# Value products of units 0 to 4 in one group, the feed-forward product behind the q and k projection, and the last batch on VectorE and ScalarE

**Profiler page.** How to read it: one execution, slowest core, us unless ns; L and a number is a source line. 1 busy time by engine, 2 the same in 40 slices (tenths; PEclk the granted TensorE clock), 3 DMA queues, 4 the chain that set the end, 5 groups by cost and what they waited for, 6 DMA issues and landing times.

```text
span 238.0 us, 10987 instructions
## 1 busy us (share of the span) xinstructions
PE 199.3 (84%) x4334; PEld 132.8 (56%) x4335; DVE 178.8 (75%) x549; ACT 161.7 (68%) x381; POOL 142.1 (60%) x285
## 2 busy tenths in 40 slices
PE   6359879899999999999899999999999999998410
PEld 3137655566666666666656666666665656764200
DVE  2818835878888888888788888888889998645521
ACT  3830055867787878787778787878787867896330
POOL 7634053442828685959576868686864345556754
PEclk9999999999999999999999999999999999999975
DMA  5397576929393749585849473958585511110001
GB/s 141 145 221 173 161 132 185 242 91 244 108 240 95 183 131 209 165 176 159 180 136 186 154 186 114 215 160 175 158 166 158 106 28 28 27 47 25 21 7 41
DMA packets 48259, 32.83 MB, mean 138 GB/s; under 512 B 4688, under 2 KB 48208, under 8 KB 48208
## 3 DMA queue, kind: packets, MB, share of 16 engines
q1 hardware_dynamic: 48064, 31.93, 54.2%
q10 hardware_dynamic: 144, 0.20, 0.4%
HBM read 17.17 MB, written 14.68 MB: 134 GB/s over the span
## 4 chain that ended last, share of the span: by engine, by line
PE 62%; DVE 14%; issue 6%; POOL 4%; DMA 3%; ACT 3%; SPq 1%; POOLq 0%; DVEq 0%; ACTq 0%
PE pv_bank L962 17%; PE dve_bank L895 10%; DVE query_max L693 8%; PE act_bank L981 6%; PE dve_bank L1023 4%; PE dve_bank L905 4%; PE act_bank L991 4%; PE dve_bank L1005 4%; PE dve_bank L972 3%; DVE ends_max L693 3%; PE act_bank L1014 2%; PE act_bank L1033 2%; PE act_bank L886 2%; DMA k_stat<-image 2%; PE dve_bank L1042 1%
## 5 line engine op out<-in xcount | busy, mean ns | idle before, releaser
L499 ACT ACTIVATE probs<-act_bank 128x512 f32<-128x512 f32 x160 | 88.1, 594 | 24.6 <-PE act_bank L905 24.5
L693 DVE TENSOR_REDUCE query_max<-dve_bank 128x2 f32<-128x512 f32 (+1 forms) x96 | 63.1, 685 | 19.3 <-PE dve_bank L905 19.3
L895 PE MATMUL dve_bank<-k_stat,q_move 48*64 48x256 bf16 (+3 forms) x1024 | 62.6, 246 | 3.5 <-DMA k_stat<-image 1.9
L886 PE MATMUL act_bank<-q_move,k_stat 50*64 50x256 bf16 (+3 forms) x1024 | 59.0, 236 | 1.4 <-issue 1.4
L895 PEld LDWEIGHTS dve_bank<-k_stat,q_move 48*64 48x64 bf16 x1024 | 42.2, 113 | 24.2 <-DVE ends_max L693 6.8
L962 PE MATMUL pv_bank<-probs,v_stat 128*32 128x256 f32 (+3 forms) x1024 | 48.5, 307 | 0.3 <-ACT probs L499 0.2
L693 DVE TENSOR_REDUCE ends_max<-dve_bank 128x8 f32<-128x512 f32 x64 | 42.9, 680 | 6.3 <-PE dve_bank L905 6.3
L905 PE MATMUL dve_bank<-causal_t,identb 64*64 64x256 bf16 (+1 forms) x320 | 43.4, 265 | 0.0
L886 PEld LDWEIGHTS act_bank<-q_move,k_stat 50*64 50x64 bf16 x1024 | 39.8, 108 | 2.8 <-issue 2.0
L905 PE MATMUL act_bank<-causal,identb 64*64 64x256 bf16 (+1 forms) x320 | 41.3, 254 | 0.0
L451 POOL TENSOR_SCALAR rstd<-moments 128x2 f32<-128x2 f32 x32 | 6.2, 193 | 51.8 <-DVE moments L806 31.3
(11 more groups left out here) (92 smaller groups left out, 337.0 us busy)
## 6 DMA issues: line engine op xcount, KB each, us to landing
image<-qk_parts SPq DMA_DIRECT2D x32, 384.0 KB, 4.0
q_move<-image SPq DMA_DIRECT2D x32, 192.0 KB, 4.3
k_stat<-image SPq DMA_DIRECT2D x32, 192.0 KB, 4.1
xt_in<-xt_dram SPq DMA_DIRECT2D x16, 128.0 KB, 4.5
x_in<-x_dram SPq DMA_DIRECT2D x16, 128.0 KB, 2.2
out_dram<-o SPq DMA_DIRECT2D x16, 128.0 KB, 1.9
q_move<-shift SPq DMA_DIRECT2D x64, 4.0 KB
wqkv<-wqkv_dram ACTq DMA_DIRECT2D x1, 192.0 KB, 2.9
```

What stands on the lines that cost most here:

```text
L499: act.activation(probs[u][:, :], act_bank[at % ACT_BANKS][:, :], ACT.Exp, scale=SCALE).then_inc(act_emptied, 1)
L693: dve.tensor_reduce(top, keys, op=ALU.max, axis=AX.X).then_inc(dve_emptied, 1)
L886: pe.matmul(bank[64 * half:64 * half + 64, at:at + TOK - blk * KB], k_stat[slot][rows, head, blk * KB:(blk + 1) * KB], q_move[slot][rows, ...
L895: pe.matmul(bank[64 * half:64 * half + 64, at:at + keys], q_move[slot][rows, head, blk * KB:keys], k_stat[slot][rows, head, 0:keys], start ...
```

**Timings so far.**

| what | value |
|---|---|
| time, median of 3 runs | 239.92 us (236.92 to 241.01) |
| profiled execution, its own time | 239.68 us |
| its span | 238.0 us |
| granted TensorE clock, mean | 0.98 |
| busy: TensorE / VectorE / ScalarE / GpSimd | 199.3 / 178.8 / 161.7 / 142.1 us |
| share of the span | 84% / 75% / 68% / 60% |
| exponentials (ScalarE) | 160 times 594 ns, 88.1 us |
| maxima (VectorE) | 96 times 685 ns and 64 times 680 ns |
| value products (TensorE) | 1024 matmuls, 48.5 us busy |
| chain that ended last | 62% TensorE, 14% VectorE, 6% issue, 4% GpSimd |

**Computes.**

```python
def attn(x, attn_w, attn_b, out_w, out_b):
    qkv = x @ attn_w.T + attn_b                       # (16, 256, 384)
    q, k, v = split(qkv.reshape(b, n, 16, 24).transpose(0, 2, 1, 3), 3, axis=-1)
    scores = einsum('bhki,bhqi->bhkq', k, q) / sqrt(8)
    scores = where(arange(n)[:, None] <= arange(n)[None, :], scores, -10000.0)
    probs = softmax(scores, axis=2)                   # over the keys
    combined = einsum('bhkq,bhkl->bhql', probs, v)
    return combined.transpose(0, 2, 1, 3).reshape(b, n, 128) @ out_w.T + out_b

def ffn(x, rhs):                                      # rhs: (128, 128)
    s_x, s_r = absmax(x, axis=2) / 127, absmax(rhs, axis=0) / 127
    return int8(round(x / s_x)) @ int8(round(rhs / s_r)) * s_x * s_r

x = layernorm(x + attn(x, ...))
x = layernorm(x + ffn(x, rhs))
```

**Change tried.** Value groups 0 and 1 (units 0, 1 and units 2, 3, 4) become one group that is computed behind unit 6. The feed-forward product after unit 3 stands behind the q and k projection. For the last batch the first norm, the residual and the second norm are computed on VectorE with the mean subtracted and the factor multiplied in one step, so GpSimd makes two of four steps for it; its row scales are done in one go; its output is stored from `y`. The second norm of batch 14 is written by ScalarE, and GpSimd takes batch 15's first factors ahead of batch 13's second ones.

```diff
--- before.py
+++ after.py
@@ -98,7 +98,7 @@
     return [(p0 + j, 1, 2 * KB * j) for j in range(4)]
 
 
-PV_GROUPS = [(0, 1), (2, 3, 4), (5, 6), (7, 8, 9)]
+PV_GROUPS = [(0, 1, 2, 3, 4), (5, 6), (7, 8, 9)]
 NPV = len(PV_GROUPS)
 PV_OF_UNIT = {u: n for n, us in enumerate(PV_GROUPS) for u in us}
 
@@ -243,6 +243,7 @@
         qk_loaded = [sem(f"qk_loaded{i}") for i in range(QK_RING)]
         shift_loaded = [sem(f"shift_loaded{s}") for s in range(2)]
         stored = sem("stored")
+        last_out = sem("last_out")
         act_filled = sem("act_filled")
         act_emptied = sem("act_emptied")
         dve_filled = sem("dve_filled")
@@ -360,8 +361,12 @@
             def store(b):
                 if not real(b):
                     return
-                wait(sp, o_made, b)
-                sp.dma_start(out[b].rearrange("(t p) d -> p t d", p=128), o[:, :, :]).then_inc(stored, 16)
+                if b == NBATCH - 1:
+                    sp.wait_ge(last_out, 2)
+                else:
+                    wait(sp, o_made, b)
+                sp.dma_start(out[b].rearrange("(t p) d -> p t d", p=128),
+                             (y if b == NBATCH - 1 else o)[:, :, :]).then_inc(stored, 16)
 
             def phase(b):
                 write_image(b + 3, 1)
@@ -446,25 +451,28 @@
 
                 if not real(b):
                     return
-                t, m = rstd[n], moments[n]
+                at_end = b == NBATCH - 1
+                t, m = rstd[0 if at_end else n], moments[0 if at_end else n]
                 wait(pool, have, b)
                 pool.tensor_scalar(t[:, 0, :], m[:, :, 1], EPS, 1.0, ALU.add, ALU.mult).then_inc(made[1], 1)
                 wait(pool, made, b, 1)
                 pool.tensor_tensor(t[:, 0, :], t[:, 0, :], minus_half[:, :], ALU.pow).then_inc(made[1], 1)
+                if at_end:
+                    return
                 wait(pool, made, b, 2)
                 pool.tensor_tensor(t[:, 1, :], m[:, :, 0], t[:, 0, :], ALU.mult).then_inc(made[1], 1)
                 wait(pool, made, b, 3)
                 pool.tensor_scalar(t[:, 1, :], t[:, 1, :], -1.0, 0.0, ALU.mult, ALU.add).then_inc(made[1], 1)
 
             def add_residual(b):
-                if not real(b):
+                if not real(b) or b == NBATCH - 1:
                     return
                 wait_place(pool, dve_emptied, DVE_AT, ("ffn", b))
                 wait(pool, o_made, b - 1)
                 pool.tensor_tensor(r[:, :, :], ffn[:, :, :], z[b % RING][:, :, :], ALU.add).then_inc(r_made[1], 1)
 
             def norm2(b):
-                if not real(b):
+                if not real(b) or b >= NBATCH - 2:
                     return
                 wait(pool, rstd2_made, b)
                 if real(b - 1):
@@ -478,10 +486,13 @@
 
             def phase(b):
                 split(b + 3, True)
-                norm_factors(b - 2, 0, y_stats, rstd_made)
+                if b < NBATCH + 1:
+                    norm_factors(b - 2, 0, y_stats, rstd_made)
                 add_bias(b - 1)
                 add_residual(b - 3)
                 split(b + 4, False)
+                if b == NBATCH:
+                    norm_factors(NBATCH - 1, 0, y_stats, rstd_made)
                 norm_factors(b - 3, 1, r_stats, rstd2_made)
                 norm2(b - 3)
 
@@ -554,6 +565,15 @@
                 wait(act, max_joined, b, s + 1)
                 wait_place(act, dve_filled, DVE_AT, (f"shift{s}", b - 1))
                 act.activation(query_max[:, s, 1], query_max[:, s, 0], ACT.Copy).then_inc(max_copied[1], 1)
+
+            def late_norm2():
+
+                b = NBATCH - 2
+                wait(act, rstd2_made, b)
+                act.wait_ge(stored, 16 * b)
+                for t in range(TILES):
+                    act.activation(o[:, t, :], r[:, t, :], ACT.Identity, bias=rstd[1][:, 1, t:t + 1],
+                                   scale=rstd[1][:, 0, t:t + 1]).then_inc(o_made[1], 1)
 
             def round_z(b):
                 if not real(b):
@@ -633,6 +653,7 @@
                         round_z(b - 2)
 
             phases(phase, {-2: set_v_columns})
+            late_norm2()
 
 
         @block.vector
@@ -762,6 +783,34 @@
                     for t in range(TILES):
                         dve.bn_aggr(moments[0][:, t, :], stats[0][:, t, :]).then_inc(y_stats[1], 1)
 
+            def last_norm1():
+
+                b = NBATCH - 1
+                wait(dve, rstd_made, b, 2)
+                for t in range(TILES):
+                    dve.tensor_scalar(z[b % RING][:, t, :], y[:, t, :], moments[0][:, t, 0:1], rstd[0][:, 0, t:t + 1],
+                                      ALU.subtract, ALU.mult).then_inc(z_made[1], 1)
+
+            def last_residual():
+
+                b = NBATCH - 1
+                wait_place(dve, dve_emptied, DVE_AT, ("ffn", b))
+                dve.tensor_tensor(xb[:, :, :], ffn[:, :, :], z[b % RING][:, :, :], ALU.add).then_inc(r_made[1], 1)
+                wait(dve, r_made, b)
+                for t in range(TILES):
+                    dve.bn_stats(stats[0][:, t, :], xb[:, t, :]).then_inc(r_stats[1], 1)
+                wait(dve, r_stats, b, 2)
+                for t in range(TILES):
+                    dve.bn_aggr(moments[0][:, t, :], stats[0][:, t, :]).then_inc(r_stats[1], 1)
+
+            def last_norm2():
+
+                b = NBATCH - 1
+                wait(dve, rstd2_made, b, 2)
+                for t in range(TILES):
+                    dve.tensor_scalar(y[:, t, :], xb[:, t, :], moments[0][:, t, 0:1], rstd[0][:, 0, t:t + 1],
+                                      ALU.subtract, ALU.mult).then_inc(last_out, 1)
+
             def scales(b, step):
 
                 if not real(b):
@@ -817,6 +866,8 @@
                         first_sum(b - 2, 1)
                     if u == 2:
                         first_sum(b - 2, 2)
+                        if b - 2 == NBATCH - 1:
+                            last_norm1()
                     if u == 3:
                         make_shift(b + 1, 0)
                         scale_ffn(b - 3)
@@ -824,15 +875,24 @@
                         join_maxima(b + 1, 1)
                     if u == 6:
                         normalise(b - 1, 0)
-                        scales(b - 2, 0)
+                        if b < NBATCH:
+                            scales(b - 2, 0)
                         normalise(b - 1, 1)
+                        if b >= NBATCH:
+                            scales(b - 2, 0)
+                            scales(b - 2, 1)
+                            scales(b - 2, 2)
                     if u == 7:
+                        if b - 3 == NBATCH - 1:
+                            last_residual()
                         second_stats(b - 3, 0)
-                        scales(b - 2, 1)
+                        if b < NBATCH:
+                            scales(b - 2, 1)
                     if u == 8:
                         make_shift(b + 1, 1)
                         second_stats(b - 3, 1)
-                        scales(b - 2, 2)
+                        if b < NBATCH:
+                            scales(b - 2, 2)
                         if -3 < b < 0:
                             second_part(b + 4)
 
@@ -860,6 +920,7 @@
             set_up()
             set_up_sums()
             phases(phase)
+            last_norm2()
 
 
         @block.tensor
@@ -960,7 +1021,7 @@
                 for u, p, blk, at in round_the_tiles(us):
                     col = 32 * (p % 4)
                     last = pe.matmul(pv_bank[col:col + 32, p // 4, blk * KB:TOK], v_stat[b % RING][:, blk, p, :],
-                                     probs[u][:, at:at + TOK - blk * KB], start=(n == 0), stop=(blk == 2),
+                                     probs[u][:, at:at + TOK - blk * KB], start=(u < 2), stop=(blk == 2),
                                      skip_group_check=True)
                 last.then_inc(pv_done[1], 1)
 
@@ -1068,18 +1129,17 @@
                     scores(b, u)
                     if u == 1:
                         project_out(b - 2)
-                        pv(b - 1, 3)
+                        pv(b - 1, 2)
                         turn_zq(b - 3)
                     if u == 3:
                         turn_maxima(b + 1, 0)
-                        feed_forward(b - 3)
                         if b >= 0:
                             project_qk(b + 4, 0)
                             project_qk(b + 4, 1)
-                        pv(b, 0)
+                        feed_forward(b - 3)
                     if u == 6:
                         turn_pv(b - 1)
-                        pv(b, 1)
+                        pv(b, 0)
                         if b == NBATCH:
                             warm_up(4)
                     if u == 8:
@@ -1089,7 +1149,7 @@
                             project_qk(b + 4, 1)
                         turn_heads(b - 1)
                         project_v(b + 1)
-                        pv(b, 2)
+                        pv(b, 1)
```

**Estimate beforehand.** The prediction had TensorE and VectorE holding each other up where the change acts. From 239.9 us it took 5 for the batches and 2 for the drain, giving 232.9 us, range 229.5 to 237.2.

**After the run.** Run time went down by 3.0%.

The changed kernel takes 232.13 us (median of 4 runs, 231.44 to 232.96); beside it the kernel before took 240.01 us (236.92 to 241.01). The ratio is 0.9701, 95% interval 0.9656 to 0.9747. The profiled execution took 231.44 us, with a span of 229.6 us against 238.0 us.

What follows compares the result with a forecast made beforehand.

Steps and rivals of the forecast that it cites:

- The wait ahead of the feed-forward product: After unit 3: TensorE waits 0.84 us (0.70 and a gap); the q and k projection fills it, unit 4's scores 1.4 us earlier.
- The cap by VectorE's idle time: Ahead of unit 4: VectorE can use only its 0.80 us of idle time, then sets the pace to unit 6.
- The cost behind unit 6: Behind unit 6: the moved value group is paid back at about 0.43 us, leaving 0.37 us gained a batch.
- The switch that falls away: Value products behind unit 6: one switch of 0.14 us falls away, so the moved group costs 0.43 instead of 0.57 us.
- Sixteen batches alike: Whole batch loop: 0.37 us saved in each of 16 batches, 5.9 us, counted as 5.
- The drain: Last batch: z about 0.5 us earlier, two GpSimd steps gone (0.5), VectorE operations 0.4, 0.3, 0.4 us shorter; 2 us after overlap.
- The way to a slower kernel: Behind unit 6: 1.2 us without scores drains VectorE and ScalarE, 0.43 us lost each batch, 244.8 us; chance of slower 0.05.

**Why the prediction was right, and which of its steps missed.**

The measured 232.13 us lie 0.8 us below the 232.9 us foretold, and inside its range. It rested on two sums, 5 us from the batches and 2 us from the drain. The main causes are shown. VectorE stood idle 0.64 us in each batch ahead of the maximum of unit 4, since TensorE reached its scores late. The change makes all of that idle time go and shortens the stretch by 0.72 us; behind unit 6 it pays 0.4 us back, so the undisturbed period falls from 11.80 to 11.48 us. Over the nine periods of batches 1 to 10 this is 2.9 us of the 8.4 us between the two spans. The new drain is 3.1 us. By the medians the drain alone takes the time from 239.91 to 236.80 us, and the two moved parts take it from there to 232.13 us.

That the total came so near is in part luck. Without the drain's 3.1 us the spans differ by 5.3 us, close to the 5 us foretold, but only about 2.1 us of it is what the prediction reasoned about: 2.9 us in those nine periods and 0.1 us in the one ahead, less 0.9 us lost in the last batches. The rest is 2.0 us up to batch 0, which the prediction did not count, and 1.1 us of phases that were disturbed in the kernel before.

**The wait ahead of the feed-forward product.** The prediction took it for 0.84 us (the maximum of 0.70 us that frees its bank, and a gap) which the projection would fill. This missed: the profile's waits have TensorE idle 0.2 us there, as it had the scores of unit 3 and the turning of the maxima to do during that maximum. The prediction read a link of the chain as idle time. With the feed-forward product moved alone beside the new drain, in front of the same value products, VectorE's idle time fell only from 0.64 to 0.38 us and the period from 11.80 to 11.54 us (235.11 us, against 236.80 us with the drain alone). So the scores of unit 4 came about 0.8 us earlier (0.26 and 0.57), not 1.4 us: from the turning of the maxima to their first matmul it is 2.34 us before and 1.51 us after. The sum did not suffer, as it had capped the gain by VectorE's idle time, and 0.8 us was still enough to take all of the 0.64 us.

**The cap by VectorE's idle time.** The prediction had VectorE use no more than the 0.80 us that it stood idle. Right in kind: with both parts moved the idle time is gone and VectorE goes from the scaling of the feed-forward product to the maximum without a gap, so TensorE's way had nothing more to give in this stretch. The size was off: 0.80 us is the longest of nine phases, six of which show 0.64 us.

**The cost behind unit 6.** The moved products were to cost 0.43 us a batch where they land, and 0.4 us were measured: VectorE's stretch from unit 4's maximum over the value products went from 5.48 to 5.87 us. The net of 0.37 us a batch was thus close to the measured 0.32 us: the gain was put at 0.80 us and was 0.72 us, the cost at 0.43 us and was 0.39 us, two errors that offset each other in part.

**The switch that falls away.** The prediction spared 0.14 us since the moved products join a group behind unit 6. The size holds; it comes from the place and not from the joining: with the two groups back to back but not joined the kernel took 232.25 us, with the same period of 11.48 us, and the 32 matmuls took 1.22 us against 1.23 us joined. The two pieces add to 1.36 us (0.57 and 0.79) apart and take 1.22 us in a row. The Trainium skill, on the page "Perfetto Trace Analysis", section "Summary: the profiler window per engine type", says that the profiler's end of a TensorE instruction is an estimate. No run here shows a true end. Counted without ends, from the first start of a group to the first start of the next matmul in the timelines, it is 0.57 and 0.80 us in the kernel before and 1.22 us for the joined group.

**Sixteen batches alike.** This missed. The prediction counted the saving for all 16 batches. In the phases without a q and k projection nothing of it is left: from batch 10 to 15 the changed kernel is 0.93 us slower. The kernel before had no idle time ahead of unit 4's maximum there, and the 0.4 us behind unit 6 are paid all the same. Four unjoined groups with the first one back after unit 3 in batches 12 to 15 measured 231.55 us (230.70 to 232.66) against 232.25 us (231.60 to 233.76) with both moved groups always behind unit 6: less by median, but the ranges overlap, so what these batches could give back is not shown.

**What was not counted.** Up to batch 0's reciprocal the changed kernel is 2.0 us ahead. In part this is a stand of TensorE near 47 us, for no shown cause, that was 0.93 us before and 0.31 us after. In part it comes with the moved group: with the new drain and that part alone the kernel reached the same point at 50.99 us, with the new drain and the feed-forward product moved alone at 51.86 us, and neither has such a stand there. So about 0.9 us is the group's, and the prediction had nothing for it.

**The drain.** 2 us were foretold and 3.1 us measured; with the drain alone the kernel took 236.80 us against 239.91 us. The three operations on VectorE and the two steps that GpSimd leaves out were seen. The three take 0.60, 0.42 and 0.60 us where they took 0.88, 0.72 and 0.89 us, so about 0.3 us less each, against 0.4, 0.3 and 0.4 us estimated. From the last statistics of batch 15's first norm the span has 11.6 us to go, where it had 13.8 us, so 2.2 us less. Missed was a further 1.0 us from the order in phase 16, the first phase without scores. The product for batch 15's heads used to stand behind batch 14's z and row maxima, and TensorE waited 1.14 us for it; in the changed kernel it waits 0.18 us. With VectorE's old order of work in that phase put back alone the kernel took 233.22 us, 1.1 us more, and its trace has 0.97 us more from batch 15's reciprocal to the end.

**The way to a slower kernel.** The prediction's rival had VectorE and ScalarE run dry during 1.2 us without scores. Both do so in part: behind unit 6 VectorE waits 0.30 us before the next maximum (nothing before), and ScalarE 0.86 us before the next exponentials (0.33 us before). But VectorE has unit 5's and 6's maxima and the heads to do meanwhile, so the price stays at 0.4 us and is covered by the 0.72 us gained.

**What to carry to other kernels.**

A link "VectorE 0.70 us" in a chain is not 0.70 us of idle time on TensorE: take the idle time from the waits or the timeline, since the engine may have had other work to do until the last moment. When two engines hold each other up through a few buffers, a shorter way on one is worth about the other's idle time in the same stretch and hardly more (0.72 us for 0.64 us here); take that idle time from several periods, and subtract what the moved work costs where it lands. Work put between two others counts by its place: look for the stretch in which the partner has work in store, and check whether the stretch looks the same in the last rounds of the loop.

**What the runs showed of the hardware that was not expected.**

TensorE stands now and then for 0.3 to 1.6 us with nothing in the profile to wait for. Between 30 and 210 us such stands of 0.25 us or more sum to 1.40 us in the kernel before, 0.31 us in the changed one, and in the first four experiments 1.64 us (feed-forward product moved), 0.55 us (groups joined), 1.89 us (only the drain) and 0.31 us (VectorE's old order of work in phase 16), in one to three places each. The kernel with both groups moved but not joined has none. That is of the size of the spread between executions of one kernel. What causes them stays open.

The granted clock of TensorE in the changed kernel's profiled execution was 0.50 from 24 to 30 us, the lower of its two levels (1.2 GHz), and 0.78 in the 6 us behind it; in the kernel before it was 1.00 in both stretches. It had fallen at the end of a stretch in which TensorE did almost nothing (0.18 of the 4 us from 8 to 12 us); in the kernel before TensorE was as idle there (0.16 us) and the clock stayed at 1.00. Yet the changed kernel came to batch 0's reciprocal at 50.85 us, while the kernels with the group moved whose clock was 1.00 from the start to 36 us came there at 50.99 us (that part and the drain alone), 51.11 us (the groups not joined) and 51.20 us (VectorE's old order of work in phase 16). And an execution of the changed kernel at a mean clock of 0.971 took 232.96 us where this one at 0.926 took 231.44 us. So the lower clock while the pipeline fills cost nothing that these runs can show.
